# S4D convolution and LoRA SwiGLU on eight cores: fp32r Toeplitz rows for the convolution, and held-back adapter gathers

## The chip, the cores and the metric

One Trainium2 chip; the same program runs on 8 cores, each on its own 16 batches and 16 heads. The metric is the device time in microseconds of the slowest core, lower is better.

## The reference

Two residual steps on x (32 batches, 64 heads, 1024 steps, fp32). The first is a causal convolution of each head with an own kernel of 1024 taps, made from 64 complex states; the second, over the last axis, a gated MLP (1024 to 2752 and back) with low-rank adapters of rank 16 chosen per batch.

```python
# step 1, per head: u = x, length per batch
dt = exp(log_dt);  A = -exp(log_A_real) + 1j * A_imag;  dtA = A * dt
Cs = (C[..., 0] + 1j * C[..., 1]) * (exp(dtA) - 1) / A
kernel = 2 * einsum('hn,hnl->hl', Cs, exp(dtA[:, :, None] * arange(1024))).real
mask = arange(1024) < length[:, None]
u_m = u * mask
y = irfft(rfft(u_m, 2048) * rfft(kernel, 2048))[..., :1024] + u_m * D   # causal convolution
x = x + y * mask
# step 2
gate = x @ W_gate.T + 0.5 * (x @ A_gate[idx].T) @ B_gate[idx].T
up   = x @ W_up.T   + 0.5 * (x @ A_up[idx].T)   @ B_up[idx].T
act  = silu(gate) * up
x = x + act @ W_down.T + 0.5 * (act @ A_down[idx].T) @ B_down[idx].T
```

## The kernel before

Each core first makes the 1024 taps of its 16 heads, in groups of 4, 4 and 8 heads: VectorE and ScalarE write tables of sines and decays (arguments, sines, tables), TensorE multiplies them (k_group), VectorE splits the result into three bf16 terms (k_out), and ScalarE's queue stores them to k_pad in HBM (store_k). Toeplitz rows of each head are read back from k_pad, 64 partitions for each head of a pair, where each partition starts one element later; the two heads of a pair are read by the queues of SyncE and ScalarE. TensorE convolves pair after pair (conv, 96 matmuls a pair, three terms of the taps against three terms of x), and VectorE adds the terms and puts the masked result into xt (evacuate). From xt, split into xhi and xlo, the MLP runs as products of high and low fp32r parts: each weight piece (128 x 1024) is loaded by SyncE's queue into a ring of 10 slots, split by ScalarE (hi) and VectorE (lo), and used in three products. The adapters' rows come by gathers of GpSimd: agraw for the gate and up projections (16 gathers), adraw and bg/bd later. Every engine works through its list in order, so the order of the calls below sets who waits for whom; the third group's taps are multiplied after the convolution of pair 1 (K_LAST_AT = 2).

Of the kernel before, what the change touches and what calls it, by code (L numbers as in the profile page):

```python
# [22 lines left out]
TB = 2  # L23
# [35 lines left out]

NS, NA = 64, 32  # L60
# [8 lines left out]
TERMS = 3  # L69
# [3 lines left out]
WARM_UP = [60, 24]  # L73
SPLIT_PAIRS = [slice(0, 3), slice(3, 5), slice(5, 7), slice(7, 8)]
K_LAST_AT = 2
# [3 lines left out]
CAB, CPH, CPOS, CTOK, CROW, CRANK, CAL, CBE, CNAL, CJ = 0, 64, 128, 136, 144, 145, 146, 147, 148, 149  # L79
# [9 lines left out]
SIN_SCALE = float(np.nextafter(np.float32(TWO_PI), np.float32(0)))  # L89

# [14 lines left out]
MASKS_AT = 8  # L105
# [52 lines left out]
def build(nc, xt_d, xr_d, idx_d, len_d, par_d, cst_d, id_d, wg0_d, wg_d, wd_d, bg0_d, bg_d, agu_d, ad_d, bd_d, out_d):  # L158
    k_d = nc.dram_tensor("k_pad", [CH, TERMS, KPAD], BF16, kind="Internal")
    k_ap = k_d.ap()  # L160

    with ExitStack() as ctx:
# [69 lines left out]
        tt = [early.take(f"tt{i}", [TERMS, TW], BF16) for i in range(NTT)]  # L232
        xb = early.take("xb", [TERMS, PAIRS, 2, C, CB], BF16)
        AGS = CB * C * 2 * RANK * 4
        at = early.skip(2 * AGS)
        agsplit = place("agsplit", at, [2, CB, C * 2 * RANK], F32R)
        agraw = place("agraw", at + AGS, [CB, C * 2 * RANK])
# [8 lines left out]
        late = Region(at, AGS)  # L246
        xr = ring_end.take("xr", [PAIRS, 2, C, CB])
        groups = []
        for g, heads in enumerate(GROUPS):
            region, n = ring_end if g < EARLY else late, heads.stop - heads.start  # L250
            t = {x: region.take(f"{x}{g}", [n, 2 * NA])[:] for x in ("ph", "k", "ph2", "mag", "trig")}
            t["ksb"] = region.take(f"ksb{g}", [n, NA])[:]
            t["kb"] = region.take(f"kb{g}", [n, TERMS, NA], BF16)[:]
            t |= {"gg": t["k"][:, :, 0:NA], "t2": t["k"][:, :, NA:], "sin": t["ph"][:, :, 0:NA], "e2": t["trig"][:, :, NA:]}
            groups.append(t)

        small = Region(first_unit, 2 * TB * CHUNK * 4)
        zero = small.take("zero", [TERMS, P], BF16)
# [4 lines left out]
        ysum = small.take("ysum", [2, 2, C * CB])  # L263
        eki = small.take("eki", [2 * CH], I32)
        wide = ("z", "ek", "er", "ep", "ang", "angk", "trig")
        s = {n: small.take("sm_" + n, [2 * CH if n in wide else CH])[:] for n in wide + (
            "dre", "dim", "v", "kk", "ed", "e2k", "e2r", "e2p", "er1", "ei", "qr", "qi",
            "u1", "u2", "u3", "u4", "u5", "rden", "cr", "ci", "c1", "c2")}
# [14 lines left out]
        s_xb = sem("s_xb")  # L283
        s_xrest = sem("s_xrest")
# [16 lines left out]
        s_tt = [sem(f"s_tt{i}") for i in range(NTT)]  # L301
        s_first = sem("s_first")
# [66 lines left out]
        def toeplitz_source(h):  # L369

            return bass.AP(tensor=k_d, offset=h * TERMS * KPAD + 1, ap=[[1, HALF], [KPAD, TERMS], [1, TW]])
# [12 lines left out]
        def k_rows(g):  # L384

            return (k_ap[GROUPS[g], :, P:KPAD].rearrange("h t (a b) -> a (h t) b", b=NA),
                    groups[g]["kb"][0:NA].rearrange("p h t b -> p (h t) b"))

        def conv_bank(h):

            return ps[2 + h % 6][:, 0:TERMS * C * CB].rearrange("p (n x) -> p n x", n=TERMS)

        def pair_banks(i):

            return banks[:, 2 + 2 * (i % 3):4 + 2 * (i % 3), 0:TERMS * C * CB]
# [15 lines left out]
        def _(sp):  # L411
# [21 lines left out]
            for i in range(EARLY_SLOTS):  # L433
                load(i)


            sp.wait_ge(s_zst, 16)
            for g in range(NG):
                if g == EARLY:

                    sp.wait_ge(s_xrest, 2 * (TERMS - 1))
                    sp.wait_ge(s_kst[EARLY - 1], 16)
                    for i in range(EARLY_SLOTS, SLOTS):
                        load(i)
                sp.wait_ge(s_kst[g], 16)
                for h in heads_of(g):
                    if h % 2 == 0:
                        if h // 2 >= NTT:
                            sp.wait_ge(s_conv, 2 * (h // 2 - NTT + 1))
                        sp.dma_start(tt[h // 2 % NTT][half_rows(h), :, :], toeplitz_source(h)).then_inc(s_tt[h // 2 % NTT], 16)  # L450
# [15 lines left out]
        def _(pool):  # L466
# [24 lines left out]
            pool.memset(zero[:, :, :], 0.0).then_inc(s_zero, 1)  # L491


            pool.wait_ge(s_idx, 32)
            step(G.tensor_scalar(clamped[:, :], idx[:, :], float(R - 1), 0.0, ALU.min, ALU.max))
            after()
            G.tensor_scalar(aoff[:, :], clamped[:, TB:], float(P), cst[:, CROW:CROW + 1], ALU.mult, ALU.add).then_inc(s_off, 1)
            step(G.tensor_scalar(brow[:, :], clamped[:, 0:TB], float(RANK), cst[:, CRANK:CRANK + 1], ALU.mult, ALU.add))
            after()
            for tb in range(TB):  # L500
                G.tensor_scalar(boff[:, tb, :], cst[:, CJ:CJ + NCHUNK], brow[:, tb:tb + 1], None, ALU.add).then_inc(s_off, 1)

# [12 lines left out]

            pool.wait_ge(s_off, 1 + TB)
            for tb in range(TB):
                gather(raw0[tb][:, :], bg0_d, boff[:, tb, 0:1], s_first)
            for b in range(CB):
                if b == MASKS_AT:  # L520
                    pool.wait_ge(s_len, 16)
                    step(G.tensor_copy(lenf[:, :], leni[:, :]))
                    after()
                    for c in range(C):
                        G.tensor_scalar(mask[:, c, :], lenf[:, :], cst[:, CPOS + c:CPOS + c + 1], None, ALU.is_gt).then_inc(s_mask, 1)
                gather(agraw[:, b, :], agu_d, aoff[:, b:b + 1], s_ag)
# [12 lines left out]
        def _(pe):  # L539
# [223 lines left out]
        def _(act):  # L763
# [137 lines left out]
        def _(dve):  # L901
# [42 lines left out]
            def angles():  # L944
# [341 lines left out]
```

## Time and profile before

| | before |
|---|---|
| time of the slowest core, median of 3 runs | 310.96 us (308.78 to 321.49) |
| the profiled execution's own time | 310.19 us |
| its span on the slowest core | 308.4 us |
| the spans of the 8 cores | 299.8 to 308.4 us |
| PE busy, share of the span | 262.7 us, 85% |
| PE weight loads | 219.0 us, 71% |
| VectorE busy | 168.4 us, 55% |
| ScalarE busy | 121.0 us, 39% |
| GpSimd busy | 67.4 us, 22% |
| high parts by ScalarE, 82 pieces, mean of one | 1006 ns |
| low parts by VectorE, 82 pieces, mean of one | 1157 ns |
| gathers of agraw on GpSimd, 16, mean of one | 1177 ns |
| reads of Toeplitz rows, 16 of 408 KB, issue to landing | 12.6 us (ScalarE's queue), 10.7 us (SyncE's) |

By stage (from the table of windows, the same core):

| stretch | PE busy | granted PE clock | DMA share |
|---|---|---|---|
| 0 to 26 us | 4.95 us | 1.00 | 0.67 |
| 26 to 60 us | 22.01 us | 0.80 | 0.70 |
| 60 to 80 us | 14.11 us | 0.74 | 0.66 |
| 80 to 105 us | 23.00 us | 1.00 | 0.68 |
| 105 to 125 us | 20.00 us | 1.00 | 0.59 |
| 125 to 160 us | 33.80 us | 1.00 | 0.77 |
| 160 to 308 us | 144.87 us | 1.00 | 0.52 |

The span runs from the first to the last instruction of a core. A group's mean mixes the shapes that share its names. In the chain of waits, each step is what released the next one; "issue" is time in which the engine waited for nothing that the profile shows. Taps and Toeplitz rows end at about 66 us, the convolution at about 81 us, and from 82.8 us on the MLP's products run.

### The profile page before, as it was taken

To read this page: it belongs to the slowest core of one execution; us is meant where nothing else is said; L and a number is where in the kernel's file an instruction comes from. 1 tells how busy PE (TensorE), PEld (TensorE's weight loads), DVE (VectorE), ACT (ScalarE), POOL (GpSimd) and SP (SyncE) were. 2 spreads that over 40 slices of the span, in tenths; PEclk is the share of its full clock that TensorE was granted. 3 is DMA by queue.
4 is the path that set the end of the run, shared out by engine and by line. 5 is a ranking of instruction groups with operands and counts; after the bars stand their busy time and mean duration, and the time that the engine had idled before them with its cause. 6 is when DMAs were issued, how large, how long until landed. Compare 5 with 4: busy or idle time off the path is not lost.

```text
span 308.4 us, 4667 instructions; the slowest of 8 cores (299.8 to 308.4 us)
## 1 busy us (share of the span) xinstructions
PE 262.7 (85%) x1942; PEld 219.0 (71%) x1942; DVE 168.4 (55%) x293; ACT 121.0 (39%) x186; POOL 67.4 (22%) x74
## 2 busy tenths in 40 slices
PE   0034829549799999899999999999999999999995
PEld 0033608539698888688888888888886888888884
DVE  2875832714796555975567666657556433433021
ACT  0741120132634264855455546556335324222001
POOL 0678850000024024820450260030000000020000
PEclk9999867958999999999999999999999999999999
DMA  7946879295099547786796598766574344532004
GB/s 166 302 127 131 218 158 305 51 217 182 4 211 325 192 158 248 223 271 197 189 317 210 198 263 247 206 211 218 188 258 142 109 163 153 185 140 68 2 0 136
DMA packets 20885, 56.20 MB, mean 182 GB/s; under 512 B 4384, under 2 KB 6688, under 8 KB 20608
## 3 DMA queue, kind: packets, MB, share of 16 engines
q1 hardware_dynamic: 13824, 39.75, 41.8%
q0 software_dynamic: 3648, 11.67, 12.7%
q10 hardware_dynamic: 3392, 4.49, 5.8%
q8 instruction: 15, 0.25, 0.3%
q14 instruction: 6, 0.05, 0.1%
HBM read 54.74 MB, written 1.16 MB: 181 GB/s over the span
## 4 chain that ended last, share of the span: by engine, by line
PE 80%; issue 4%; DMA 4%; DVE 4%; ACT 1%; DVEq 0%
PE banks L541 78%; DMA tt<-k_pad 3%; PE banks L661 2%; DVE lo L1065 1%; DMA k_pad<-kb 1%; PE banks L668 1%; DVE adsplit L1065 0%; DVE ysum L1084 0%; ACT hi L765 0%; DVE prod L1115 0%; DVE xt L1085 0%; PE banks L600 0%; ACT acthi L765 0%; DVE kb L1030 0%; DVE kb L1027 0%
## 5 line engine op out<-in xcount | busy, mean ns | idle before, releaser
L1065 DVE TENSOR_TENSOR lo<-raw,hi 128x1024 fp32r<-128x1024 f32 (+1 forms) x82 | 94.0, 1157 | 68.8 <-ACT hi L765 65.5
L765 ACT ACTIVATE hi<-raw 128x1024 fp32r<-128x1024 f32 (+1 forms) x82 | 81.3, 1006 | 98.5 <-DMA raw<-wd 35.4
L541 PE MATMUL banks<-hi,xhi 128*128 128x512 f32 (+1 forms) x176 | 68.7, 391 | 2.0 <-ACT xhi L765 2.0
L541 PE MATMUL banks<-lo,xhi 128*128 128x512 f32 (+1 forms) x176 | 67.8, 385 | 0.0
L541 PE MATMUL banks<-hi,xlo 128*128 128x512 f32 (+1 forms) x176 | 46.9, 385 | 0.0
L541 PE MATMUL banks<-xb,tt 64*128 64x96 bf16 (+16 forms) x768 | 32.2, 241 | 14.7 <-DMA tt<-k_pad 7.4
L541 PEld LDWEIGHTS banks<-xb,tt 64*128 64x128 bf16 x768 | 26.5, 102 | 20.5 <-issue 9.8
L468 POOL DMA_INDIRECT raw<-bg,boff x10 | 17.0, 1696 | 101.9 <-PE banks L541 101.3
L541 PEld LDWEIGHTS banks<-hi,xhi 128*128 128x128 f32 x176 | 33.1, 188 | 8.0 <-ACT xhi L765 2.1
L541 PEld LDWEIGHTS banks<-hi,xlo 128*128 128x128 f32 x176 | 32.9, 188 | 6.4
L541 PEld LDWEIGHTS banks<-lo,xhi 128*128 128x128 f32 x176 | 33.1, 188 | 5.9
L541 PE MATMUL banks<-hi,acthi 128*128 128x512 f32 x88 | 36.9, 419 | 0.0
L541 PE MATMUL banks<-lo,acthi 128*128 128x512 f32 (+1 forms) x88 | 35.0, 398 | 0.0
L541 PE MATMUL banks<-hi,actlo 128*128 128x512 f32 x84 | 26.0, 390 | 0.0
L468 POOL DMA_INDIRECT adraw<-ad,aoff x16 | 19.5, 1221 | 21.4 <-PE banks L541 16.8
L468 POOL DMA_INDIRECT agraw<-agu,aoff x16 | 18.8, 1177 | 4.7 <-issue 4.7
L541 PE MATMUL banks<-trig,k 128*32 128x32 f32 x32 | 1.9, 220 | 20.3 <-DVE k L1018 20.3
L541 PEld LDWEIGHTS banks<-lo,acthi 128*128 128x128 f32 (+1 forms) x88 | 16.7, 189 | 3.1 <-issue 1.1
L541 PEld LDWEIGHTS banks<-hi,acthi 128*128 128x128 f32 x88 | 16.5, 188 | 2.7 <-issue 0.7
L541 PEld LDWEIGHTS banks<-hi,actlo 128*128 128x128 f32 x84 | 15.8, 188 | 3.6
L468 POOL DMA_INDIRECT raw<-bd,boff x2 | 1.9, 936 | 71.7 <-PE banks L541 71.7
L541 PEld LDWEIGHTS banks<-trig,k 128*32 128x32 f32 x32 | 1.6, 133 | 20.4 <-issue 20.3
(147 smaller groups left out, 273.4 us busy)
## 6 DMA issues: line engine op xcount, KB each, us to landing
raw<-wg SPq DMA_DIRECT2D x40, 512.0 KB, 4.2
raw<-wd SPq DMA_DIRECT2D x22, 512.0 KB, 3.9
tt<-k_pad ACTq DMA_DIRECT2D x8, 408.0 KB, 12.6
tt<-k_pad SPq DMA_DIRECT2D x8, 408.0 KB, 10.7
raw<-wg SPq DMA_DIRECT2D x8, 192.0 KB, 8.5
xr<-xr ACTq DMA_DIRECT2D x1, 1024.0 KB, 7.3
xt<-xt SPq DMA_DIRECT2D x1, 1024.0 KB, 8.8
out<-silu SPq DMA_DIRECT2D x4, 128.0 KB, 2.0
```

The lines of the kernel that those rows point to most:

```text
L468: pool.indirect_dma_start(dst, None, table, bass.IndirectOffsetOnAxis(ap=offsets, axis=0)).then_inc(signal, 16)
L541: return nc.tensor.matmul(out, w, x, start=start, stop=stop, skip_group_check=True)
L661: last = nc.tensor.transpose(bank(j, tb, 0)[0:r, n * P:(n + 1) * P], prod[tb][:, at:at + r], ident[:, :])
L668: nc.tensor.matmul(down_bank(tb, k // 4)[:, k % 4 * P:(k % 4 + 1) * P], x_tile(xt, k, tb), ident[:, :], start=k % 4 == 0, stop=False, is_t ...
L765: return nc.scalar.activation(out, in_, ACT.Copy)
L1065: return V.tensor_tensor(out, a, b, ALU.subtract)
```

## The change

The taps are stored as fp32 (k_pad has one row of fp32 a head instead of three of bf16). A pair's Toeplitz rows are read as fp32 in one transfer by SyncE's queue (ttraw, 128 x 1088), then split into two fp32r parts by ScalarE (tt_hi) and VectorE (tt_lo), and x likewise (xs_hi, xs_lo). A pair takes 64 matmuls: the high part of the taps against both parts of x, the low part against the high part of x. k_out becomes one addition, of a tile (skip) that GpSimd fills with 1 + D. The arguments and sines fold the phase by an absolute value, the coefficients are computed in another order, and ScalarE computes only four heads' decays ahead of the first sines. The third group's taps are multiplied after pair 0 (K_LAST_AT = 1). The weight pieces 4 to 9 are loaded between the Toeplitz reads. The last twelve of the 16 gathers of agraw wait until four pairs' rows have their high part (GATHERED_AFTER = 4). The warm-up products between the groups go from 60 and 24 of 128 columns in bf16 to 18 and 12 of 512 columns in fp32r. xr and the groups' tiles get other places in SBUF.

```diff
...
+LOADED_AFTER = {1: (4, 5, 6), 4: (7,), 5: (8,), 6: (9,)}
...
-TERMS = 3
...
-WARM_UP = [60, 24]
+WARM_UP = [18, 12]
...
-K_LAST_AT = 2
+K_LAST_AT = 1
+K_STORED_BEFORE = 8
...
-MASKS_AT = 8
+MASKS_AT = 4
+GATHERED_AFTER = 4
...
-    k_d = nc.dram_tensor("k_pad", [CH, TERMS, KPAD], BF16, kind="Internal")
+    k_d = nc.dram_tensor("k_pad", [CH, KPAD], F32, kind="Internal")
...
-        tt = [early.take(f"tt{i}", [TERMS, TW], BF16) for i in range(NTT)]
-        xb = early.take("xb", [TERMS, PAIRS, 2, C, CB], BF16)
+        tt, ttraw = [], []
+        def toeplitz_home(region):
+            at = region.skip(2 * TW * 4)
+            tt.append(place(f"tt{len(tt)}", at, [2, TW], F32R))
+            ttraw.append(place(f"ttraw{len(ttraw)}", at + TW * 4, [TW]))
...
+        xs = place("xs", at, [2, PAIRS, 2, C, CB], F32R)
+        xr = place("xr", at + PAIRS * 2 * C * CB * 4, [PAIRS, 2, C, CB])
...
-        def toeplitz_source(h):
-            return bass.AP(tensor=k_d, offset=h * TERMS * KPAD + 1, ap=[[1, HALF], [KPAD, TERMS], [1, TW]])
+        def toeplitz_source(pair):
+            return bass.AP(tensor=k_d, offset=2 * pair * KPAD + 1, ap=[[KPAD, 2], [1, HALF], [1, TW]])
...
-            return (k_ap[GROUPS[g], :, P:KPAD].rearrange("h t (a b) -> a (h t) b", b=NA),
-                    groups[g]["kb"][0:NA].rearrange("p h t b -> p (h t) b"))
+            return k_ap[GROUPS[g], P:KPAD].rearrange("h (a b) -> a h b", b=NA), groups[g]["ksb"][0:NA]
...
-            return ps[2 + h % 6][:, 0:TERMS * C * CB].rearrange("p (n x) -> p n x", n=TERMS)
+            return ps[2 + h % 6][:, 0:2 * C * CB].rearrange("p (n x) -> p n x", n=2)
...
-            sp.dma_start(k_ap[:, :, 0:P], zero[0:CH, :, :]).then_inc(s_zst, 16)
-            sp.dma_start(xt[:, :, :, :, :], xt_d).then_inc(s_xt, 16)
-            sp.dma_start(ident[:, :], id_d).then_inc(s_id, 16)
+            sp.dma_start(k_ap[:, 0:P], zero[0:CH, :]).then_inc(s_zst, 16)
+            sp.dma_start(xr[:, :, :, :, :], xr_d).then_inc(s_xr, 16)
...
-            for i in range(EARLY_SLOTS):
+            def toeplitz(pair):
+                if pair >= NTT:
+                    sp.wait_ge(s_conv, 2 * (pair - NTT + 1))
+                sp.dma_start(ttraw[pair % NTT][:, :], toeplitz_source(pair)).then_inc(s_tt[pair % NTT], 16)
+            for i in range(4):
                 load(i)
+            sp.dma_start(xt[:, :, :, :, :], xt_d).then_inc(s_xt, 16)
+            sp.dma_start(ident[:, :], id_d).then_inc(s_id, 16)
             sp.wait_ge(s_zst, 16)
             for g in range(NG):
-                if g == EARLY:
-                    sp.wait_ge(s_xrest, 2 * (TERMS - 1))
-                    sp.wait_ge(s_kst[EARLY - 1], 16)
-                    for i in range(EARLY_SLOTS, SLOTS):
+                sp.wait_ge(s_kst[g], 16)
+                for pair in range(GROUPS[g].start // 2, GROUPS[g].stop // 2):
+                    toeplitz(pair)
+                    for i in LOADED_AFTER.get(pair, ()):
                         load(i)
-                sp.wait_ge(s_kst[g], 16)
-                for h in heads_of(g):
-                    if h % 2 == 0:
-                        if h // 2 >= NTT:
-                            sp.wait_ge(s_conv, 2 * (h // 2 - NTT + 1))
-                        sp.dma_start(tt[h // 2 % NTT][half_rows(h), :, :], toeplitz_source(h)).then_inc(s_tt[h // 2 % NTT], 16)
...
+            step(pool.memset(skip[:, :, :], 0.0))
...
+            pool.wait_ge(s_in, 16)
+            G.tensor_scalar(skip[0:1, :, 0:1].rearrange("p h b -> p (h b)"), par[0:1, 5, :], 1.0, None, ALU.add).then_inc(s_skip, 1)
...
+                    pool.wait_ge(s_tthi, GATHERED_AFTER)
                 gather(agraw[:, b, :], agu_d, aoff[:, b:b + 1], s_ag)
...
-                some = xb[:, 0, 0, 0, :, :].rearrange("p c b -> p (c b)")
+                some = xs[:, 0, 0:2].rearrange("p i q c b -> p (i q c b)")
                 for _ in range(n):
-                    mm(conv_bank(5)[:, 0, :], some, some, True, True)
-            pe.wait_ge(s_xb, 1)
+                    mm(ps[7][:, 0:CHUNK], some[:, 0:P], some, True, True)
             for g in range(EARLY):
                 k_group(g)
+                if g == 0:
+                    pe.wait_ge(s_xshi, 1)
                 warm_up(WARM_UP[g])
             def conv(h, d, q, i):
...
                 half, at = half_rows(h), d * P - q * HALF + HALF
                 w = tt[h // 2 % NTT][half, i, at:at + P]
-                x = xb[half, 0:TERMS - i, h // 2, q, 0:C - d, :].rearrange("p t c b -> p t (c b)")
-                return mm(conv_bank(h)[:, 0:TERMS - i, d * CB:], w, x, (d, q, i) == (0, 0, 0), (d, q, i) == (C - 1, 1, TERMS - 1))
+                x = xs[half, 0:2 - i, h // 2, q, 0:C - d, :].rearrange("p t c b -> p t (c b)")
+                return mm(conv_bank(h)[:, 0:2 - i, d * CB:], w, x, (d, q, i) == (0, 0, 0), (d, q, i) == (C - 1, 1, 1))
             for n in range(PAIRS):
                 if n == K_LAST_AT:
                     k_group(EARLY)
                 for m, pairs in enumerate(X_PARTS):
                     if n == pairs.start:
-                        pe.wait_ge(s_xrest, (TERMS - 1) * (m + 1))
-                pe.wait_ge(s_tt[n % NTT], 32 * (n // NTT + 1))
+                        pe.wait_ge(s_xslo, m + 1)
+                pe.wait_ge(s_ttlo, n + 1)
                 if n >= 3:
                     pe.wait_ge(s_x1, n - 2)
                 for d in range(C):
                     for q in range(2):
-                        for i in range(TERMS):
+                        for i in range(2):
                             even, odd = conv(2 * n, d, q, i), conv(2 * n + 1, d, q, i)
                 even.then_inc(s_conv, 1)
                 odd.then_inc(s_conv, 1)
...
-                act.wait_ge(s_arg, g + 1)
-                nc.scalar.activation(t["sin"], t["ph"][:, :, 0:NA], ACT.Sin, scale=SIN_SCALE).then_inc(s_trig, 1)
-                nc.scalar.activation(t["trig"], t["ph2"], ACT.Sin, scale=SIN_SCALE).then_inc(s_trig, 1)
+                act.wait_ge(s_arg, 2 * g + 1)
+                scale, shift, quarter = (cst[:, x:x + 1] for x in (CSCALE, CSHIFT, CQUARTER))
+                nc.scalar.activation(t["sin"], t["k"][:, :, 0:NA], ACT.Sin, scale=SIN_SCALE).then_inc(s_trig, 1)
+                act.wait_ge(s_arg, 2 * g + 2)
+                nc.scalar.activation(t["trig"][:, :, 0:NA], t["trig"][:, :, 0:NA], ACT.Sin, bias=quarter, scale=-SIN_SCALE).then_inc(s_trig, 1)
+                nc.scalar.activation(t["e2"], t["e2"], ACT.Sin, bias=shift, scale=scale).then_inc(s_trig, 1)
             def store_k(g):
                 act.wait_ge(s_ksb, g + 1)
                 act.dma_start(*k_rows(g)).then_inc(s_kst[g], 16)
-            def load_odd(h):
-                act.dma_start(tt[h // 2 % NTT][half_rows(h), :, :], toeplitz_source(h)).then_inc(s_tt[h // 2 % NTT], 16)
-            act.dma_start(xr[:, :, :, :, :], xr_d).then_inc(s_xr, 16)
+            def xs_hi(m):
+                copy(xs[:, 0, X_PARTS[m]], xr[:, X_PARTS[m]]).then_inc(s_xshi, 1)
+            def tt_hi(pair):
+                act.wait_ge(s_tt[pair % NTT], 16 * (pair // NTT + 1))
+                copy(tt[pair % NTT][:, 0, :], ttraw[pair % NTT][:, :]).then_inc(s_tthi, 1)
+            act.wait_ge(s_zero, 1)
+            nc.scalar.activation(warm[:, :], zero[:, 0:1], ACT.Exp)
             act.wait_ge(s_dre, 1)
             act.wait_ge(s_idx, 32)
-            for h in range(CH):
+            for h in heads_of(0):
                 magnitudes(h)
             act.wait_ge(s_small, 1)
-            nc.scalar.activation(s["trig"], s["ang"], ACT.Sin, scale=SIN_SCALE).then_inc(s_smallA, 1)
+            nc.scalar.activation(s["trig"][:, 0:CH], s["v"], ACT.Sin, scale=SIN_SCALE)
+            nc.scalar.activation(s["trig"][:, CH:2 * CH], s["va"], ACT.Sin, bias=cst[:, CQUARTER:CQUARTER + 1],
+                                 scale=-SIN_SCALE).then_inc(s_smallA, 1)
             sines(0)
             act.wait_ge(s_xr, 16)
-            copy(xb[:, 0], xr[:, :, :, :, :]).then_inc(s_xb, 1)
+            xs_hi(0)
+            for h in range(GROUPS[1].start, K_STORED_BEFORE):
+                magnitudes(h)
             store_k(0)
-            act.wait_ge(s_zst, 16)
-            act.wait_ge(s_kst[0], 16)
-            for h in heads_of(0):
-                if h % 2:
-                    load_odd(h)
-            act.wait_ge(s_xrest, 1)
-            copy(xb[:, 1, X_PARTS[0]], xr[:, X_PARTS[0]]).then_inc(s_xb, 1)
+            for h in range(K_STORED_BEFORE, CH):
+                magnitudes(h)
             sines(1)
+            xs_hi(1)
             store_k(1)
-            act.wait_ge(s_xrest, 3)
-            copy(xb[:, 1, X_PARTS[1]], xr[:, X_PARTS[1]]).then_inc(s_xb, 1)
-            act.wait_ge(s_kst[1], 16)
-            for h in heads_of(1):
-                if h % 2:
-                    load_odd(h)
             sines(EARLY)
+            tt_hi(0)
...
-            for i in range(2):
+            piece_hi(0)
+            tt_hi(1)
+            piece_hi(1)
+            store_k(EARLY)
+            tt_hi(2)
+            piece_hi(2)
+            tt_hi(3)
+            piece_hi(3)
+            x_hi(0)
+            tt_hi(4)
+            for i in range(4, 6):
                 piece_hi(i)
-            store_k(EARLY)
-            for i in range(2, 5):
-                piece_hi(i)
-            act.wait_ge(s_kst[EARLY], 16)
-            for h in heads_of(EARLY):
-                if h % 2:
-                    if h // 2 >= NTT:
-                        act.wait_ge(s_conv, 2 * (h // 2 - NTT + 1))
-                    load_odd(h)
-            x_hi(0)
+            tt_hi(5)
+            piece_hi(6)
+            x_hi(1)
+            tt_hi(6)
+            piece_hi(7)
+            tt_hi(7)
+            x_hi(2)
             act.wait_ge(s_first, 16 * TB)
             for tb in range(TB):
                 copy(hi0[tb][:, :], raw0[tb][:, :]).then_inc(s_firsthi, 1)
-            for i in range(5, 8):
-                piece_hi(i)
-            x_hi(1)
+            x_hi(3)
             piece_hi(8)
-            x_hi(2)
             act.wait_ge(s_ag, 16 * CB)
             a_hi(0)
-            x_hi(3)
+            a_hi(1)
             piece_hi(9)
-            a_hi(1)
...
-                step(V.tensor_copy(s["ang"][:, 0:CH], v))
-                yield step(V.tensor_scalar(s["ang"][:, CH:2 * CH], v, 0.25, None, ALU.add))
-                yield step(V.tensor_scalar(s["angk"], s["ang"], MAGIC, MAGIC, ALU.add, ALU.subtract))
-                V.tensor_tensor(s["ang"], s["ang"], s["angk"], ALU.subtract).then_inc(s_small, 1)
+                V.scalar_tensor_tensor(s["va"], v, -1.0, v, ALU.mult, ALU.max).then_inc(s_small, 1)
...
             def arguments(g):
                 t = groups[g]
                 yield step(V.tensor_tensor(t["ph"], over_steps(s["v"], g, 2 * NA), over_heads(CAB, g), ALU.mult))
                 yield step(V.tensor_scalar(t["k"], t["ph"], MAGIC, MAGIC, ALU.add, ALU.subtract))
-                yield step(V.tensor_tensor(t["ph"], t["ph"], t["k"], ALU.subtract))
-                yield step(V.tensor_tensor(t["ph2"], t["ph"], over_heads(CPH, g), ALU.add))
-                yield step(V.tensor_scalar(t["k"], t["ph2"], MAGIC, MAGIC, ALU.add, ALU.subtract))
-                V.tensor_tensor(t["ph2"], t["ph2"], t["k"], ALU.subtract).then_inc(s_arg, 1)
+                V.tensor_tensor(t["k"], t["ph"], t["k"], ALU.subtract).then_inc(s_arg, 1)
+                dve.wait_ge(s_arg, 2 * g + 1)
+                step(V.scalar_tensor_tensor(t["trig"][:, :, 0:NA], t["k"][:, :, 0:NA], -1.0, t["k"][:, :, 0:NA], ALU.mult, ALU.max))
+                V.scalar_tensor_tensor(t["e2"], t["k"][:, :, NA:], cst[:, CFOLD:CFOLD + 1], t["k"][:, :, NA:], ALU.mult, ALU.max).then_inc(s_arg, 1)
...
             def k_out(g):
-                t, heads = groups[g], GROUPS[g]
                 dve.wait_ge(s_kmm, g + 1)
-                k = k_bank(g).rearrange("p (h b) -> p h b", b=NA)
-                first = k[0:1, :, 0:1].rearrange("p h b -> p (h b)")
-                after(step(V.scalar_tensor_tensor(first, first, 1.0, par[0:1, 5, heads], ALU.add, ALU.add)))
-                after(step(V.tensor_copy(t["kb"][0:NA, :, 0], k)))
-                after(step(V.tensor_tensor(t["ksb"][0:NA], k, t["kb"][0:NA, :, 0], ALU.subtract)))
-                after(step(V.tensor_copy(t["kb"][0:NA, :, 1], t["ksb"][0:NA])))
-                V.tensor_tensor(t["kb"][0:NA, :, 2], t["ksb"][0:NA], t["kb"][0:NA, :, 1], ALU.subtract).then_inc(s_ksb, 1)
+                V.tensor_tensor(groups[g]["ksb"][0:NA], k_bank(g).rearrange("p (h b) -> p h b", b=NA), skip[0:NA, GROUPS[g]],
+                                ALU.add).then_inc(s_ksb, 1)
             def paced(chain):
...
                         reached[0] = next(chain, reached[0])
                 return go_on
-            def x_rest(n, m, seen):
-                dve.wait_ge(s_xb, seen)
-                part = X_PARTS[m]
-                left = xb[:, 2, part] if n else xr[:, part]
-                V.tensor_tensor(left, xr[:, part], xb[:, n, part], ALU.subtract).then_inc(s_xrest, 1)
+            def sub(out, a, b):
+                return V.tensor_tensor(out, a, b, ALU.subtract)
+            def xs_lo(m):
+                dve.wait_ge(s_xshi, m + 1)
+                sub(xs[:, 1, X_PARTS[m]], xr[:, X_PARTS[m]], xs[:, 0, X_PARTS[m]].bitcast(F32)).then_inc(s_xslo, 1)
+            def tt_lo(pair):
+                dve.wait_ge(s_tthi, pair + 1)
+                home = tt[pair % NTT]
+                sub(home[:, 1, :], ttraw[pair % NTT][:, :], home[:, 0, :].bitcast(F32)).then_inc(s_ttlo, 1)
             arguments_1, arguments_2 = paced(arguments(1)), paced(arguments(EARLY))
             tables(0)
-            arguments_1(2)
+            arguments_1(1)
+            dve.wait_ge(s_skip, 1)
             k_out(0)
-            x_rest(0, 0, 1)
-            arguments_1(4)
-            x_rest(1, 0, 2)
+            arguments_1(3)
+            xs_lo(0)
+            arguments_2(1)
             tables(1)
+            arguments_2(1)
+            k_out(1)
             arguments_2(2)
-            k_out(1)
-            x_rest(0, 1, 1)
-            arguments_2(4)
-            x_rest(1, 1, 3)
-            def sub(out, a, b):
-                return V.tensor_tensor(out, a, b, ALU.subtract)
+            xs_lo(1)
...
-                after(step(V.tensor_reduce(y, pair_banks(i).rearrange("p h (n x) -> p h x n", n=TERMS), AX.X, ALU.add)))
+                after(step(V.tensor_reduce(y, pair_banks(i).rearrange("p h (n x) -> p h x n", n=2), AX.X, ALU.add)))
...
+            tt_lo(0)
             tables(EARLY)
             piece_lo(0)
+            tt_lo(1)
             k_out(EARLY)
             dve.wait_ge(s_mask, C)
             dve.wait_ge(s_xt, 16)
-            for i in range(3):
-                evacuate(i)
             piece_lo(1)
+            evacuate(0)
+            tt_lo(2)
+            piece_lo(2)
+            evacuate(1)
+            tt_lo(3)
+            piece_lo(3)
+            evacuate(2)
+            tt_lo(4)
+            x_lo(0)
             evacuate(3)
-            x_lo(0)
-            piece_lo(2)
+            piece_lo(4)
+            tt_lo(5)
             evacuate(4)
-            piece_lo(3)
+            piece_lo(5)
+            piece_lo(6)
+            tt_lo(6)
             evacuate(5)
             x_lo(1)
+            piece_lo(7)
+            tt_lo(7)
             evacuate(6)
-            piece_lo(4)
+            evacuate(7)
             x_lo(2)
-            evacuate(7)
             x_lo(3)
-            for i in range(5, 9):
-                piece_lo(i)
+            piece_lo(8)
             a_lo(0)
+            a_lo(1)
             piece_lo(9)
-            a_lo(1)
...
```

The part left out moves the arithmetic on adapter offsets on GpSimd behind the quotient's, lets the tables' sine products go ahead of the wait for the decays, renames semaphores, moves constants' columns and places tiles; coefficients multiplies the quotient by alpha and beta ahead of the decay's factor instead of behind it.

## Rows read from the trace of the kernel before

**Rows 1.** Chain of waits, 0 to 125 us: start us, us, what
```profile
46.18 5.68 PE banks L541 x106
...
53.74 3.85 DMA k_pad<-kb
...
57.61 8.23 DMA tt<-k_pad
...
65.89 14.97 PE banks L541 x384
```

**Rows 2.** Groups of instructions by shape, 20 to 110 us: busy us, mean ns | idle before
```profile
L1065 DVE TENSOR_TENSOR lo<-raw,hi 128x1024 fp32r<-128x1024 f32 x9 | 10.8, 1221 | 1.9 <-ACT hi L765 1.7
```

**Rows 3.** Timeline of PE, 250 to 262 us: start us, us, what
```profile
249.99 0.28 PE L541 MATMUL banks<-adsplit,acthi 128*128 128x256 f32 x1
250.11 0.23 PE L541 MATMUL banks<-adsplit,actlo 128*128 128x128 f32 x1
250.17 0.44 PE L541 MATMUL banks<-hi,acthi 128*128 128x512 f32 x1
```

More of the change, by code:

```diff
@@ L89 @@
 SIN_SCALE = float(np.nextafter(np.float32(TWO_PI), np.float32(0)))
+QUARTER = float(np.float32(TWO_PI / 4))
 def width(i):
@@ L231, in build @@
         early = Region(start, 2 * ACTS + 2 * ADS)
-        tt = [early.take(f"tt{i}", [TERMS, TW], BF16) for i in range(NTT)]
-        xb = early.take("xb", [TERMS, PAIRS, 2, C, CB], BF16)
+        tt, ttraw = [], []
[3 more added lines that the diff above has]
+            ttraw.append(place(f"ttraw{len(ttraw)}", at + TW * 4, [TW]))
+        for i in range(NTT - 2):
+            toeplitz_home(early)
+        at = early.skip(2 * PAIRS * 2 * C * CB * 4)
+        xs = place("xs", at, [2, PAIRS, 2, C, CB], F32R)
+        xr = place("xr", at + PAIRS * 2 * C * CB * 4, [PAIRS, 2, C, CB])
         AGS = CB * C * 2 * RANK * 4
-        at = early.skip(2 * AGS)
+        at = early.at + 2 * (2 * TW * 4) - AGS
+        for i in range(2):
+            toeplitz_home(early)
         agsplit = place("agsplit", at, [2, CB, C * 2 * RANK], F32R)
-        agraw = place("agraw", at + AGS, [CB, C * 2 * RANK])
+        agraw = early.take("agraw", [CB, C * 2 * RANK])
+        assert early.at == at + 2 * AGS
         FW = 2 * NARROW
@@ L245, in build @@
         ring_end = Region(ring_at + EARLY_SLOTS * 2 * PW * 4, (SLOTS - EARLY_SLOTS) * 2 * PW * 4)
-        late = Region(at, AGS)
-        xr = ring_end.take("xr", [PAIRS, 2, C, CB])
         groups = []
         for g, heads in enumerate(GROUPS):
[L250 to L253, printed above, removed]
+            n = heads.stop - heads.start
+            t = {x: ring_end.take(f"{x}{g}", [n, 2 * NA])[:] for x in ("ph", "k", "trig", "mag")}
+            t["ksb"] = ring_end.take(f"ksb{g}", [n, NA])[:]
             t |= {"gg": t["k"][:, :, 0:NA], "t2": t["k"][:, :, NA:], "sin": t["ph"][:, :, 0:NA], "e2": t["trig"][:, :, NA:]}
             groups.append(t)
+        skip = ring_end.take("skip", [CH, NA])
         small = Region(first_unit, 2 * TB * CHUNK * 4)
-        zero = small.take("zero", [TERMS, P], BF16)
+        zero = small.take("zero", [P])
         par = small.take("par", [6, CH])
@@ L282, in build @@
         s_xr = sem("s_xr")
-        s_xb = sem("s_xb")
-        s_xrest = sem("s_xrest")
+        s_xshi = sem("s_xshi")
+        s_xslo = sem("s_xslo")
+        s_skip = sem("s_skip")
         s_zero = sem("s_zero")
@@ L301, in build @@
         s_tt = [sem(f"s_tt{i}") for i in range(NTT)]
+        s_tthi = sem("s_tthi")
+        s_ttlo = sem("s_ttlo")
         s_first = sem("s_first")
@@ L489, in after @@
                 pool.wait_ge(s_poolchain, count[0])
-            pool.memset(zero[:, :, :], 0.0).then_inc(s_zero, 1)
-            pool.wait_ge(s_idx, 32)
-            step(G.tensor_scalar(clamped[:, :], idx[:, :], float(R - 1), 0.0, ALU.min, ALU.max))
+            pool.memset(zero[:, :], 0.0).then_inc(s_zero, 1)
+            step(pool.memset(skip[:, :, :], 0.0))
             after()
[L497 to L501, printed above, removed]
+            pool.wait_ge(s_in, 16)
+            G.tensor_scalar(skip[0:1, :, 0:1].rearrange("p h b -> p (h b)"), par[0:1, 5, :], 1.0, None, ALU.add).then_inc(s_skip, 1)
             pool.wait_ge(s_dre, 1)
@@ L514, in _ @@
             G.tensor_tensor(s["qi"], s["u3"], s["u4"], ALU.add).then_inc(s_quotient, 1)
+            pool.wait_ge(s_idx, 32)
+            step(G.tensor_scalar(clamped[:, :], idx[:, :], float(R - 1), 0.0, ALU.min, ALU.max))
+            after()
+            G.tensor_scalar(aoff[:, :], clamped[:, TB:], float(P), cst[:, CROW:CROW + 1], ALU.mult, ALU.add).then_inc(s_off, 1)
+            step(G.tensor_scalar(brow[:, :], clamped[:, 0:TB], float(RANK), cst[:, CRANK:CRANK + 1], ALU.mult, ALU.add))
+            after()
+            for tb in range(TB):
+                G.tensor_scalar(boff[:, tb, :], cst[:, CJ:CJ + NCHUNK], brow[:, tb:tb + 1], None, ALU.add).then_inc(s_off, 1)
             pool.wait_ge(s_off, 1 + TB)
@@ L580, in _ @@
                     for q in range(2):
-                        for i in range(TERMS):
+                        for i in range(2):
                             even, odd = conv(2 * n, d, q, i), conv(2 * n + 1, d, q, i)
@@ L965, in coefficients @@
             def coefficients():
+                al, be, nal = (cst[:, x:x + 1] for x in (CAL, CBE, CNAL))
                 dve.wait_ge(s_quotient, 3)
@@ L988, in arguments @@
+                step(V.tensor_tensor(s["u6"], s["wi"], s["ei"], ALU.mult))
+                yield step(V.tensor_tensor(s["qi"], s["wr"], s["ei"], ALU.mult))
+                step(V.tensor_tensor(s["c1"], s["wr"], s["er1"], ALU.mult))
+                yield step(V.tensor_tensor(s["c2"], s["wi"], s["er1"], ALU.mult))
+                step(V.tensor_tensor(s["c1"], s["c1"], s["u6"], ALU.add))
+                yield step(V.tensor_tensor(s["c2"], s["c2"], s["qi"], ALU.subtract))
             def arguments(g):
@@ L1010, in tables @@
                 t = groups[g]
-                dve.wait_ge(s_trig, 2 * g + 2)
+                dve.wait_ge(s_trig, 3 * g + 3)
+                step(V.tensor_tensor(t["t2"], t["sin"], over_steps(s["c2"], g, NA), ALU.mult))
+                after(step(V.tensor_tensor(t["gg"], t["trig"][:, :, 0:NA], over_steps(s["c1"], g, NA), ALU.mult)))
+                last = step(V.tensor_tensor(t["gg"], t["gg"], t["t2"], ALU.add))
                 dve.wait_ge(s_magA, GROUPS[g].stop)
-                step(V.tensor_tensor(t["gg"], t["trig"][:, :, 0:NA], over_steps(s["c1"], g, NA), ALU.mult))
-                after(step(V.tensor_tensor(t["t2"], t["sin"], over_steps(s["c2"], g, NA), ALU.mult)))
-                last = step(V.tensor_tensor(t["gg"], t["gg"], t["t2"], ALU.add))
                 step(V.tensor_tensor(t["e2"], t["e2"], t["mag"][:, :, NA:], ALU.mult))
@@ L1198, in constants @@
     cst[:, CAB + NA:CAB + 2 * NA] = np.arange(NA)
-    cst[:, CPH:CPH + NA] = 0.25
-    cst[:, CPH + NA:CPH + 2 * NA] = np.where(p < NS, 0.25, 0.0)[:, None]
     cst[:, CPOS:CPOS + C] = P * np.arange(C)[None, :] + p[:, None]
@@ L1207, in constants @@
     cst[:, CNAL] = -cst[:, CAL]
+    cst[:, CFOLD] = np.where(p < NS, -1.0, 1.0)
+    cst[:, CSCALE] = np.where(p < NS, -SIN_SCALE, SIN_SCALE)
+    cst[:, CSHIFT] = np.where(p < NS, QUARTER, 0.0)
+    cst[:, CQUARTER] = QUARTER
     cst[:, CJ:CJ + NCHUNK] = R * RANK * np.maximum(np.arange(NCHUNK) - 1, 0)
```

34 lines of the change are left out of this document (15 added, 19 removed).

## The prediction

> Until the first gate-and-up product at 82.8 us the kernel is bound by a relay, not by TensorE: make the convolution kernel, store it, read it back as Toeplitz rows, convolve. The last round of that relay is the path [rows 1]: TensorE ends pair 1 and the third group's table products at 51.9 us, VectorE writes three bf16 terms until 53.7, the store takes 3.85 us, the Toeplitz reads 8.23, and the last four pairs 14.97, up to 80.9 us. Behind it 225.6 us of products run at full clock almost without a gap; the change doesn't touch them.
>
> The change starts that last round earlier. The third group's products come after pair 0, not pair 1, so they no longer wait for the second pair's rows, which came only at 46.2 us [rows 1]; twelve gathers no longer share the queues with those rows; five steps of writing k (1.9 us) become one. I put the third store's issue at 38 to 40 us instead of 53.7: about 15 us gained.
>
> Added are two splits of each pair's rows, 1.0 us on ScalarE and 1.2 on VectorE by the rows of a slightly narrower piece [rows 2], once on the path: minus 2. A pair goes from 96 to 64 matmuls. In fp32r, products of 256 and 128 columns started 0.12 and 0.06 us apart, their weights loaded beneath [rows 3], so 64 of them cost at most 64 x 0.06 = 3.8 us, as much as the 3.7 us of a pair before (14.97 / 4), and less where the two row halves overlap: 0 to 3 us gained over four pairs. Row reads of 557 KB a pair, one behind the other with weights between, may set the pace instead: 0 to 2 us lost. The sum is about 15 - 2 + 2 = 15 us, which gives 296 us.
>
> The strongest way to slower: in fp32r with 64 rows the loads don't hide under the matmuls, and each pair pays 64 x 0.188 us = 12 us; eight pairs from 30 us end near 126 instead of 81, and the kernel takes 356 us. The spacing in [rows 3] speaks against it.
>
> I predict 296 us, with 287 to 304 us as the range; chances: 0.84 faster by over 2%, 0.10 within 2%, 0.06 slower by over 2%.

## The result and the profile after

The change made the kernel slower by a sixth. The medians are over all ten runs; in some runs of either kernel the cores of one die ran at a lower clock, and the ratio leaves those runs out.

| | before | after |
|---|---|---|
| time of the slowest core, median | 310.14 us (10 runs) | 363.63 us (10 runs) |
| ratio, with its 95% interval | | 1.171 (1.167 to 1.175) |
| span of the profiled execution, slowest core | 308.4 us | 361.5 us |
| spans of the 8 cores | 299.8 to 308.4 us | 357.1 to 361.5 us |
| mean granted clock of TensorE, by core | 0.955 to 0.971 | 0.846 to 0.853 |
| end of the convolution | 80.9 us | 130.4 us |

Of the 53.1 us that the span grew, 49.5 stand ahead of the end of the convolution. From the first MLP product on, the span takes 229.4 us (132.1 to 361.5) against 225.6 before (82.8 to 308.4). The page of the kernel after, its parts 1 and 2 (the span in 40 slices of 9 us, digits in tenths):

```profile
PE 291.0 (80%) x1632; PEld 250.4 (69%) x1632; DVE 168.6 (47%) x281; ACT 132.7 (37%) x200; POOL 60.7 (17%) x76
...
PEclk9995555555555558999999999999999999999999
DMA  6913111154211007936795696795856635553003
GB/s 135 282 54 106 53 54 54 71 149 152 101 52 52 12 4 240 299 133 181 228 289 186 187 291 213 223 284 179 242 183 192 207 116 172 174 167 125 0 0 116
```

The clock is at half from about 29 us to about 138 us. In five of the eleven slices between 27 and 127 us the DMA engines move 52 to 54 GB/s and are busy for a tenth of their time; the others hold loads of weights and gathers besides, or the end of the reads. The chain of waits after, 0 to 160 us (start us, us, what), with the lines that answer to [rows 1]:

```profile
20.02 25.35 DMA ttraw<-k_pad
...
48.18 7.45 DMA k_pad<-ksb
...
56.17 8.96 SPq L451
...
66.38 12.22 SPq L451
...
79.19 15.11 SPq L451
...
94.34 26.50 DMA ttraw<-k_pad
...
123.36 7.04 PE banks L565 x64
```

Before 123 us the chain never goes through TensorE. It goes through the reads of the Toeplitz rows and through SyncE's queue, where even the issue of a weight piece (L451) takes 9 to 15 us behind these reads; in the first experiment below, with faster reads, the same issues take 0.57 us. The store of the third group was issued at 48.2 us, not at 38 to 40. The view of the tile ttraw tells who waited for the rows, or for the splits behind them (us, times):

```profile
  ACT tt L790: 79.0, 8
  DVE tt L1067: 60.1, 7
  POOL agraw L489: 48.5, 1
  PE banks L565: 41.5, 7
```

In a window that holds one such read and nothing else of size, the view of the DMA queues of the kernel after says (50 to 56 us):

```profile
DMA packets 101, 0.30 MB, mean 50 GB/s; under 512 B 34, under 2 KB 34, under 8 KB 100
...
q1 hardware_dynamic: 66, 0.29, 12.0%
```

Two of 16 engines would be 12.5%. A pair's 557,056 bytes (128 rows of 1088 fp32; 544 KB in the profile's units) at 52 GB/s take 10.7 us; the rows of the first pairs were there 10.9 and 12.9 us apart (their splits begin at 34.5, 45.4 and 58.3 us), the later ones 10.8 to 14.6 us. The records of single DMA packets show the two engines directly: between 98 and 118 us exactly two packets of this queue were in flight for 19.2 of the 20 us, and three for the rest. In the kernel before, TensorE could begin 8.23 us after the reads of the last four pairs were issued together [rows 1], and all their 3.3 MB had come by about 73 us, some 15 us after issue, so that the rows end there and not at 66 us.

### The profile page after: what moved, and what is told of

Its sections match the earlier page's. It is cut to its first block, busy times and chain, and to the rows that moved or that the text cites. A ratio compares the mean times of both kernels' runs of the same rounds, so it can differ in the third digit from the quotient of the medians.

```text
span 361.5 us, 4042 instructions; the slowest of 8 cores (357.1 to 361.5 us)
## 1 busy us (share of the span) xinstructions
PE 291.0 (80%) x1632; PEld 250.4 (69%) x1632; DVE 168.6 (47%) x281; ACT 132.7 (37%) x200; POOL 60.7 (17%) x76
## 4 chain that ended last, share of the span: by engine, by line
PE 59%; DMA 18%; SPq 13%; issue 5%; DVE 2%; ACT 1%; POOL 1%; DVEq 0%; POOLq 0%
PE banks L565 57%; DMA ttraw<-k_pad 14%; SPq L451 11%; DMA k_pad<-ksb 2%; DMA adraw<-ad,aoff 2%; PE banks L686 1%; POOL adraw L489 1%; SPq L459 1%; ACT tt L790 1%; DVE tt L1067 0%; PE banks L693 0%; DVE lo L1067 0%; DVE adsplit L1067 0%; ACT adsplit L790 0%; DVE ysum L1109 0%
## 5 line engine op out<-in xcount | busy, mean ns | idle before, releaser
L565 PE MATMUL banks<-xs,tt 64*128 64x64 f32 (+11 forms) x512 | 56.5, 400 | 47.9 <-DVE tt L1067 41.5
L565 PEld LDWEIGHTS banks<-xs,tt 64*128 64x128 f32 x512 | 55.5, 328 | 49.2 <-issue 25.4
L565 PE MATMUL banks<-hi,xhi 128*128 128x512 f32 (+1 forms) x176 | 69.9, 397 | 1.7 <-ACT xhi L790 1.7
L565 PE MATMUL banks<-lo,xhi 128*128 128x512 f32 (+1 forms) x176 | 68.9, 392 | 0.0
L565 PE MATMUL banks<-hi,xlo 128*128 128x512 f32 (+1 forms) x176 | 47.9, 391 | 0.0
L1067 DVE TENSOR_TENSOR tt<-ttraw,tt 128x1088 fp32r<-128x1088 f32 x8 | 10.3, 1292 | 70.0 <-ACT tt L790 60.1
L790 ACT ACTIVATE tt<-ttraw 128x1088 fp32r<-128x1088 f32 x8 | 8.9, 1109 | 79.0 <-DMA ttraw<-k_pad 79.0
L489 POOL DMA_INDIRECT raw<-bg,boff x10 | 11.3, 1127 | 113.9 <-PE banks L565 113.3
L489 POOL DMA_INDIRECT agraw<-agu,aoff x16 | 16.9, 1057 | 53.1 <-ACT tt L790 48.5
L489 POOL DMA_INDIRECT adraw<-ad,aoff x16 | 20.5, 1278 | 24.2 <-PE banks L565 19.6
```

What stands on the lines that cost most here:

```text
L489: pool.indirect_dma_start(dst, None, table, bass.IndirectOffsetOnAxis(ap=offsets, axis=0)).then_inc(signal, 16)
L565: return nc.tensor.matmul(out, w, x, start=start, stop=stop, skip_group_check=True)
L790: return nc.scalar.activation(out, in_, ACT.Copy)
L1067: return V.tensor_tensor(out, a, b, ALU.subtract)
```

## The experiments

**The rows of each head in a transfer of their own.** The kernel after, with only the form of the read changed.

```diff
-            return bass.AP(tensor=k_d, offset=2 * pair * KPAD + 1, ap=[[KPAD, 2], [1, HALF], [1, TW]])
+            return bass.AP(tensor=k_d, offset=h * KPAD + 1, ap=[[1, HALF], [1, TW]])
...
-                sp.dma_start(ttraw[pair % NTT][:, :], toeplitz_source(pair)).then_inc(s_tt[pair % NTT], 16)
+                for h in (2 * pair, 2 * pair + 1):
+                    sp.dma_start(ttraw[pair % NTT][half_rows(h), :], toeplitz_source(h)).then_inc(s_tt[pair % NTT], 16)
```

ScalarE waits for both transfers of a pair (32 in place of 16).

> The changed kernel, with the Toeplitz rows of a pair read by two transfers of 64 rows, one a head, in place of one transfer whose outermost dimension counts the 2 heads; same bytes, same queue, same packets of 4352 bytes. Theory A (a transfer with 2 as its outermost count runs on 2 of the 16 DMA engines, which gives 54 GB/s and a pair every 10.5 us): reads run at 200 GB/s or more, a pair's rows take 2 to 4 us, the convolution ends at 62 to 72 us instead of 130, and the time is 295 to 305 us instead of 363.6. Theory B (fp32 rows in large packets from one small stretch of HBM are slow by themselves, or fp32r matmuls at half clock with 7.0 us a pair set the pace): two transfers of the same bytes change nothing, 355 to 368 us; if TensorE alone set the pace, eight pairs of 7 us from 37 us would end near 93 us, 325 us. The Trainium skill (DMA Engines & DGE: The Complete Guide, on how many engines a transfer gets) is on the side of theory A: it says the number of engines is the largest count up to 16 that divides the slowest dimension of both sides.

(The page of the Trainium skill meant here has the title "DMA: Bandwidth & Descriptors".) Measured: 325.89 us (four runs, 324.81 to 327.67), 37.7 us less than the kernel after, and still 16.7 us more than the kernel before on the same chip (309.18 us). The view of the tile ttraw gives the time of a head's rows from issue to landing:

```profile
DMA to landing us min/median/max: 4.0/5.2/5.7
```

The DMA engines move 235 GB/s (core 5) and 245 (core 3) between 40 and 60 us, gathers and weights included, instead of 53, and for the first reads, between 21 and 26 us, mostly 14 to 17 packets of the queue were in flight where the kernel after has two. So the form of the transfer is the largest part, and theory A holds for the rate, but the time missed its 295 to 305 us by 21. What is left is TensorE. The table of windows of this run, for two of its cores (us, then PE, PEld, DVE, ACT and POOL busy with counts, granted clock, DMA share, GB/s); first core 1, then core 5:

```profile
31.00:36.00 5.00, 5.00 (x96) 4.96 (x97) 4.36 (x7) 2.53 (x3) 0.00 (x0) 1.00 0.50 123
...
60.00:80.00 20.00, 20.00 (x192) 20.00 (x190) 7.88 (x12) 4.50 (x7) 0.00 (x0) 0.50 0.00 1
```

```profile
31.00:36.00 5.00, 5.00 (x57) 4.91 (x56) 1.44 (x4) 0.44 (x1) 0.00 (x0) 0.50 0.69 157
...
40.00:60.00 20.00, 20.00 (x190) 20.00 (x192) 8.87 (x12) 4.08 (x6) 11.04 (x11) 0.50 1.03 235
60.00:80.00 20.00, 20.00 (x192) 20.00 (x190) 7.87 (x12) 4.50 (x7) 0.00 (x0) 0.50 0.02 4
```

Both cores work without a gap between 31 and 36 us, on convolution matmuls and table products of the third group, core 1 with 96 matmuls at full clock (2.4 GHz), core 5 with 57 at half clock (1.2 GHz). From 60 us on both are at half clock, with 192 matmuls in 20 us. The timelines of TensorE of the same two cores, first core 1, then core 5, show a pair at full clock and a stream of seven pairs at half:

```profile
27.18 3.75 PE L566 MATMUL banks<-xs,tt 64*128 64x256 f32 x64 [2.33 <-DVE tt L1068]
```

```profile
34.66 47.95 PE L566 MATMUL banks<-xs,tt 64*128 64x256 f32 x448
```

VectorE's sums after each pair of core 3 show the pace to the hundredth:

```profile
66.49 0.69 DVE L1110 TENSOR_REDUCE ysum<-banks 128x256 f32<-128x512 f32 x1 [1.59 <-PE banks L566]
73.32 0.69 DVE L1110 TENSOR_REDUCE ysum<-banks 128x256 f32<-128x512 f32 x1 [4.01 <-PE banks L566]
80.14 0.69 DVE L1110 TENSOR_REDUCE ysum<-banks 128x256 f32<-128x512 f32 x1 [2.66 <-PE banks L566]
```

A pair takes 6.83 us, 106.7 ns for each of its 64 matmuls, which is 128 columns at 1.2 GHz. On core 5 the weight loads start two by two, one for each row half, every 0.213 us, whatever the 16 to 256 columns of the matmuls that follow; on core 1 at full clock, every 0.11 us. So a pair costs what its weight loads cost one after the other. In the bf16 convolution of the kernel before, at full clock, the distance from two matmuls to the next two follows the columns instead, from 0.16 us behind 384 columns to 0.03 us behind 48.

**The source's rows cut into four blocks.** As the kernel with a transfer a head, with an outermost count of 4 written into the source.

```diff
-            return bass.AP(tensor=k_d, offset=h * KPAD + 1, ap=[[1, HALF], [1, TW]])
+            return bass.AP(tensor=k_d, offset=h * KPAD + 1, ap=[[HALF // 4, 4], [1, HALF // 4], [1, TW]])
```

> As the kernel with one transfer a head, but each head's source is written as 4 blocks of 16 rows, so its outermost count is 4. Theory A: if the split is kept in the instruction, each transfer runs on 4 engines, about 105 GB/s, a pair's rows every 5.3 us, the convolution ends 35 to 45 us earlier than in the changed kernel, 318 to 330 us; if the split is merged back into 64 rows, it is the same as one transfer a head. Theory B: the split changes nothing against one transfer a head, whatever that takes.

Measured: 325.99 us (three runs, 325.11 to 353.37), and the rows' time to landing is 5.8 us in the median against 5.2. Nothing changed, as was expected if the blocks are merged back into 64 rows, which they can be without a change of any address. The trace doesn't tell whether they were, so this run says nothing about a count of 4.

**The same, with the gathers not held back.** The kernel with a transfer a head, without GpSimd's wait.

```diff
-                    pool.wait_ge(s_tthi, GATHERED_AFTER)
```

> As the kernel with one transfer a head, and without GpSimd's wait that holds the last twelve gathers of the gate and up adapters back until four pairs' rows are split. It prices the second half of the change once the reads are fast. If the gathers share the queues with the first rows to their cost, as I forecast, it is 2 to 5 us slower than with the hold; if they find free room, it is within 1 us of it.

Measured: 320.38 us, 5.5 us less than with the hold; the ratio to the kernel before is 1.034 (1.025 to 1.042). The hold costs time, where I had expected it to save some. Where it costs is seen core by core, between 40 and 60 us (us, PE busy, clock, DMA share, GB/s). With the hold, cores 3 and 5:

```profile
40.00:60.00 20.00, 10.83 (x88) 0.50 1.01 245
...
40.00:60.00 20.00, 20.00 (x190) 0.50 1.03 235
```

Without it, the same two cores:

```profile
40.00:60.00 20.00, 19.46 (x184) 0.50 0.77 177
...
40.00:60.00 20.00, 20.00 (x192) 0.50 0.96 185
```

The hold puts the twelve gathers on top of the last pairs' rows and the weight pieces, and the DMA engines are full. On cores 0 to 3 TensorE then stands still between matmuls for 4 to 9 of these 20 us, in pauses that the profile calls "issue"; on cores 4 to 7, with queues as full, it doesn't pause, and there the hold costs nothing: their spans are 311.4 to 312.9 us with it and 312.0 to 315.8 without. The kernel before has such pauses too, on core 2 between 36.5 and 46.2 us. Why they meet some cores, and what TensorE lacks in them, isn't settled by these runs.

**The transfer of the change brought into the kernel before.** bf16 terms, splits and products as before; only the two heads of a pair are read by one transfer, for each of the three terms.

```diff
-            return bass.AP(tensor=k_d, offset=h * TERMS * KPAD + 1, ap=[[1, HALF], [KPAD, TERMS], [1, TW]])
+            return bass.AP(tensor=k_d, offset=(h * TERMS + term) * KPAD + 1, ap=[[TERMS * KPAD, 2], [1, HALF], [1, TW]])
...
-                        sp.dma_start(tt[h // 2 % NTT][half_rows(h), :, :], toeplitz_source(h)).then_inc(s_tt[h // 2 % NTT], 16)
+                        for term in range(TERMS):
+                            sp.dma_start(tt[h // 2 % NTT][:, term, :], toeplitz_source(h, term)).then_inc(s_tt[h // 2 % NTT], 16)
```

The loads of the odd heads on ScalarE's queue go, and TensorE waits for all three transfers.

> The kernel before, bf16 terms and all, with one thing of the change brought in: the rows of the 2 heads of a pair are read by the same transfer, so that its outermost count is 2 (three transfers a pair, one for each bf16 term, all on SyncE's queue). Theory A (2 of 16 DMA engines, about 52 GB/s): 816 KB a pair takes 16 us, eight pairs from 24 us are there near 150 us instead of 66, and the kernel takes 375 to 395 us instead of 309. Theory B (fp32 rows, their splits or fp32r products make the changed kernel slow, not the form of the transfer): within 5 us of 309.

Measured: 408.82 us in one run, beside 310.16 us for the kernel before: 98.7 us more, above even the 375 to 395 us of theory A. Its queues between 116 and 136 us:

```profile
DMA packets 471, 1.02 MB, mean 51 GB/s; under 512 B 8, under 2 KB 8, under 8 KB 470
...
q1 hardware_dynamic: 470, 1.01, 13.1%
```

With other data, other packets and another type, the rate is again 51 GB/s and the share 13%, and the kernel that had none of the rest of the change lost more than the change did, as a pair has 816 KB here and not 544. The fp32 rows themselves are cleared. This kernel also reads by one queue where the kernel before has two; that isn't the cause, since the kernel with a transfer a head has one queue as well and moves 235 GB/s.

**Products to lift the clock.** The kernel with a transfer a head and free gathers, with 16 products a pair of 128 rows and 512 columns that nobody reads.

```diff
+            def filler():
+                some = xs[:, 0, 0:2].rearrange("p i q c b -> p (i q c b)")
+                mm(ps[1][:, 0:CHUNK], some[:, 0:P], some, True, True)
...
                     for q in range(2):
+                        filler()
                         for i in range(2):
```

> The changed kernel with one transfer a head and the gathers not held back (320 us), plus 16 products a pair of 128 rows and 512 columns whose result nobody reads, one ahead of each four convolution matmuls. Theory C (the 64-row fp32r matmuls follow each other at the pace of their weight loads, too thinly to lift TensorE's clock, and so take 107 ns each at 1.2 GHz): the granted clock goes from 0.50 to over 0.9 in the convolution, the 64 matmuls of a pair take 3.4 us instead of 6.8, the fillers 3.4 us, and the time stays within 4 us of 320. Theory D (the clock is low for another reason and stays low): a pair takes 6.8 + 6.8 = 13.7 us, the convolution ends near 140 us instead of 86, and the time is 370 to 378 us.

Measured: 428.32 us. The clock was not lifted: on the slowest core it stayed at 0.50 from 34 us to the end of the convolution. Cores 2 and 3 began the convolution at 1.00 and fell to 0.50 at about 41 us, without a pause of TensorE since 28 us. Theory C's forecast failed, and theory D's time was missed as well, since the fillers and the 64-row matmuls don't overlap (timeline of PE):

```profile
60.62 0.63 PE L565 MATMUL banks<-xs,tt 64*128 64x128 f32 x4
61.18 0.79 PE L565 MATMUL banks<-xs 128*128 128x512 f32 x1
61.91 0.64 PE L565 MATMUL banks<-xs,tt 64*128 64x128 f32 x4
```

The weight loads of the 64-row matmuls start only 0.72 us after the filler's start. By VectorE's sums a pair takes 20.7 us, 1.29 us for one filler and four matmuls, and not 13.7 us. So these products don't lift the clock, though the profile shows TensorE busy without a gap; whether others would, and why it stays low, is open.

**Half of the convolution's matmuls.** The kernel with a transfer a head and free gathers (320 us), without the products of the taps' low part.

```diff
-                        for i in range(2):
+                        for i in range(1):
```

> The changed kernel with one transfer a head and the gathers not held back (320 us), without the products of the taps' low part: 32 matmuls a pair instead of 64. If TensorE's matmuls set the pace of the convolution once the reads are fast, eight pairs take 27 us less, the convolution ends at 60 to 66 us instead of 86, and the time is 293 to 299 us. If the reads, the splits or the order of the work set it, the end moves by less than half of that and the time stays above 307 us.

Measured: 299.20 us, 21.2 us less; the ratio to the kernel before is 0.966 (0.961 to 0.972), though this kernel leaves out a third of the convolution's products. The convolution ends at 67.6 us instead of 85.9, just short of the 60 to 66 us expected, and the time misses its 293 to 299 us by 0.2. So TensorE's matmuls did set the pace. The gain is 21 us and not 27 because the reads come next: the chain of waits of this run holds

```profile
32.68 8.54 DMA ttraw<-k_pad
...
47.51 13.92 DMA ttraw<-k_pad
```

## Why the prediction was wrong

**The main cause: the Toeplitz reads ran at 52 GB/s.** The change reads the rows of two heads by one transfer whose source begins with a dimension of count 2; before, each head had its own transfer that begins with a count of 64. The new transfers kept the DMA engines 12 to 13% busy, with two packets in flight for 19.2 of 20 us, so 2 engines of 16, and a pair's rows came 10.8 to 14.6 us after those of the pair before. With a transfer a head and nothing else altered the kernel took 325.9 us instead of 363.6, so this form costs 37.7 of the 53.5 us lost. The cross-check goes the same way: the kernel before with such transfers, and bf16 terms as ever, took 408.8 us instead of 310.2, at 51 GB/s and a share of 13%. The Trainium skill, page "DMA: Bandwidth & Descriptors", section "Why a DMA increments its semaphore by 16 and not by 1", states the rule: a transfer gets the largest number of engines up to 16 that divides the slowest dimension, other than 1, of both its source and its destination. The trace agrees: counts of 2 and 128 allow 2 engines, and 12.0 to 13.1% of 16 engines' time was measured.

**The step that failed in the prediction** was the term for these reads. It said "0 to 2 us lost" for row reads of 557 KB a pair, one behind the other. That term was worked out from no rate: it holds only if the new reads run about as fast as the old ones, and the prediction says nothing of the transfer's dimensions. The measured term is 37.7 us lost. It also made the first step false: the third group's taps were to be stored at 38 to 40 us, and were at 48.2 us, behind the slow rows of the second pair; with a transfer a head this store was issued at 35.3 us (32.0 to 37.4 by core), so the time of that step was right but for the reads.

Its reason was partly misread. The prediction says that before the change the second pair's rows came only at 46.2 us. But the slowest core had matmuls of that pair under way at 42.0 us, and stood still between them in pauses for which the profile names no wait; 46.2 us is where its unbroken run begins. On the other cores of that kernel the third group's taps were stored at 42.7 to 53.4 us, against 53.7 on this one. The sum has a slip besides: it takes 2 us of gain for two terms (0 to 3 us gained, 0 to 2 us lost) whose middle is 0.5.

**The second cause: a pair costs 6.8 us of TensorE at half clock, not 3.8 at most.** This step failed too: even with the reads mended, 325.9 us lies far outside the 287 to 304 us forecast. The bound of 64 matmuls at 0.06 us each came from rows at full clock. At full clock it holds: with a transfer a head, the granted clock of one core stayed 1.00 up to 40 us and the 64 matmuls of its first pair took 3.75 us. But on six of the eight cores the clock fell to 0.50 about when the convolution began, after a pause of TensorE of 2.3 to 4.1 us (the core that kept its clock had paused for 2.3 us too, so the pause alone doesn't tell them apart), and once at 0.50 it stayed there through 50 us of unbroken fp32r matmuls, 6.83 us a pair. The bf16 convolution of the kernel before also began its last round at 0.50, after a wait of 7.4 us, but was at 0.87 between 70 and 74 us and at 1.00 from 74 us on; at full clock its 96 matmuls took 3.24 us a pair. The pace of 106.7 ns a matmul is that of 128 columns at 1.2 GHz, and it is the same for matmuls of 16 and of 256 columns, so it is set by the weight loads, all of 128 columns. In bf16 a pair's matmuls are 34 ns apart at full clock, less than the 53 ns that 128 columns take at 2.4 GHz. On weight loads the Trainium skill, page "TensorE: Matmul & The Clock Gate", section "Weight-path perf modes — Fast Weight Load (FWL) and DoubleRow", says that the faster load is on for 128 weights of a type other than FP32. The trace agrees for bf16, with 94 ns for a load in the median; fp32r, whose operands the profile lists as f32, takes 188 ns at full clock and 330 ns at half, as if without it. So a third fewer matmuls bought nothing at full clock, 3.75 us a pair against 3.24, and at half clock they cost twice that. With the reads mended, TensorE's matmuls set the pace: leaving out half of them took the kernel from 320.4 to 299.2 us.

**The rival named in the prediction** was near in time (356 us) and not in mechanism. It had the weight loads exposed at 0.188 us each, 12 us a pair. It was right that the loads set the pace of these matmuls, but they follow each other at 0.107 us at half clock and 0.059 at full, and in the changed kernel this pace was hidden behind the reads. That its time came within 8 us of the measured 363.6 is luck.

**The hold of the gathers went the other way.** I counted on it as a help to the rows. With the reads mended, taking the hold away made the kernel faster, from 325.9 to 320.4 us. The gathers held back land on the last pairs' rows and fill the DMA engines between 40 and 60 us (share 1.0), and TensorE of cores 0 to 3 stood still there for 4 to 9 us; the spans of cores 4 to 7 didn't shorten without the hold (311.4 to 312.9 us with it, 312.0 to 315.8 without). In the changed kernel with its slow reads its price wasn't measured.

**What held, and a smaller miss.** The two splits a pair cost 1.1 us on ScalarE and 1.3 us on VectorE, and the five steps of writing k became one of 0.4 us. The MLP behind the convolution was to stay untouched, at full clock; it takes 229.4 against 225.6 us. Its first 116 products, which now begin at half clock, take 25.2 us instead of 22.6, and the stretch behind them, in which the chain goes through the splits and the gathered adapter rows, takes 26.7 us instead of 25.6.

The sum of what was measured: 363.6 less 37.7 (form of the transfers) less 5.5 (hold) is 320.4 us; on the chip of the last two measurements the kernel before took 309.2. What is left shows in the profiled executions, 317.7 against 308.4 us: a convolution that ends at 85.9 us instead of 80.9, and an MLP of 230.1 us (87.6 to 317.7) instead of 225.6. That a full clock in the convolution would win these back was not shown: the products put in to lift the clock didn't lift it, and the kernel took 428.3 us.

## What to carry to other kernels

When a transfer is rewritten, compare its outermost count as well as its bytes: a read over 2 heads x 64 rows left all queues together at 50 to 58 GB/s where nothing else of size ran, and a pair's rows 10.8 to 14.6 us apart; with 64 rows a transfer each head's rows landed 4.0 to 5.7 us after issue and the queues together moved 235 GB/s. In a profile, a DMA share that stands at a round fraction of the engines (0.125) while everybody waits for DMA is the sign of it. Price short matmuls at both clock levels before trusting a spacing taken from a dense stretch, and don't delay transfers that nobody waits for into a stretch whose queues are already full.

## What was unexpected of the hardware

- The same stream of 64-row fp32r matmuls ran at clock 1.00 on one core and at 0.50 on another of the same run, unbroken on both between 31 and 36 us, and at 0.50 it never rose in 50 us, while the MLP's 128-row products, and the bf16 convolution, were back at 1.00 some 3 to 6 us after they began.
- With 128-row products put between these matmuls, two cores that had begun at 1.00 fell to 0.50 at about 41 us, 13 us into a stream in which the profile shows TensorE never idle.
- When SyncE's queue stood behind such slow reads, the issue of a single weight piece took 9.0 to 15.1 us, against 0.57 us with a transfer a head.
- 128-row products put between 64-row ones didn't overlap with them: one of 512 columns and four short ones took 1.29 us at half clock, and the short ones' weight loads began 0.72 us after the long one.
